# TensorE's loop of a banded-attention kernel turns at another point: from Q to PV instead of from V to the output projection

**Profile.** The page is one execution under the profiler, slowest core; times in us unless marked ns, Lnnn a source line. Parts: engine busy times, 40 slices in busy tenths (PEclk is TensorE's granted clock), DMA queues, the critical chain, the costliest instruction groups (busy, mean ns, idle before and its releaser), DMA issues.

```text
span 1962.6 us, 100352 instructions
## 1 busy us (share of the span) xinstructions
PE 1924.9 (98%) x43220; PEld 1662.7 (85%) x43220; DVE 1710.7 (87%) x2635; ACT 1077.3 (55%) x2839; POOL 774.6 (39%) x514
## 2 busy tenths in 40 slices
PE   7889999999999999999999999999999999999999
PEld 7768888888888888888888888888888888888887
DVE  8969999999999999999988888888888888888887
ACT  0045565656565565656566556565655556565654
POOL 0034344344444434444344343444444344444432
PEclk9999999999999999999999999999999999999999
DMA  9968767666766666674555555555565555656553
GB/s 390 365 158 225 218 172 197 184 188 173 202 183 176 192 188 190 171 205 135 142 157 136 157 147 145 159 139 159 137 160 144 151 153 142 161 135 159 141 142 98
DMA packets 551737, 342.20 MB, mean 174 GB/s; under 512 B 284320, under 2 KB 547360, under 8 KB 547616
## 3 DMA queue, kind: packets, MB, share of 16 engines
q1 hardware_dynamic: 551712, 341.93, 62.4%
HBM read 203.43 MB, written 67.11 MB: 138 GB/s over the span
## 4 chain that ended last, share of the span: by engine, by line
PE 88%; DVE 7%; DMA 2%; issue 2%; ACT 1%; SPq 0%; DVEq 0%; ACTq 0%
PE ring L444 75%; PE ps_o L444 10%; DMA stat_x<-in_x 2%; PE ring L455 2%; DVE prob L1025 1%; DVE res L1007 1%; DVE total L1021 1%; DVE nat_moments L822 1%; DVE oT L991 1%; DVE v_sb L985 1%; DVE score L960 1%; ACT ps_o L689 0%; DVE peak L978 0%; DVE x_turn L953 0%; DVE probT L1030 0%
## 5 line engine op out<-in xcount | busy, mean ns | idle before, releaser
L444 PE MATMUL ring<-xT,w_hi 128*128 128x512 f32 x3088 | 972.9, 396 | 0.9 <-ACT k_sb L658 0.7
L444 PEld LDWEIGHTS ring<-xT,w_hi 128*128 128x128 f32 x3088 | 561.9, 188 | 118.7 <-ACT k_sb L658 1.1
L444 PE MATMUL ring<-xT,w_lo 128*128 128x512 f32 x1544 | 607.9, 394 | 0.0
L689 ACT ACTIVATE ps_o<-score,peak 128x64 f32<-128x64 f32 x2032 | 504.9, 305 | 185.4 <-DVE oT L991 179.5
L696 ACT ACTIVATE oT<-ps_o 128x1024 fp32r<-128x1024 f32 x127 | 130.6, 1029 | 579.4 <-PE ps_o L444 579.4
L769 POOL TENSOR_TENSOR res<-res,b_out 128x1024 f32<-128x1024 f32 x128 | 308.6, 2411 | 314.9 <-DMA res<-in_x 314.8
L782 POOL CAST xT<-x_turn 128x1024 fp32r<-128x1024 f32 x127 | 132.1, 1040 | 718.9 <-PE ring L444 706.3
L444 PE MATMUL ring<-wo_hi,oT 128*128 128x256 f32 x2064 | 374.7, 277 | 1.2 <-DVE oT L999 0.6
L444 PEld LDWEIGHTS ring<-xT,w_lo 128*128 128x128 f32 x1544 | 290.4, 188 | 65.2
L444 PEld LDWEIGHTS ring<-wo_hi,oT 128*128 128x128 f32 x2064 | 321.1, 188 | 8.0 <-ACT q_sb L666 1.6
L784 POOL TENSOR_TENSOR xT<-x_turn,xT 128x1024 fp32r<-128x1024 f32 x127 | 302.6, 2383 | 10.2
(11 more groups left out here) (92 smaller groups left out, 1903.7 us busy)
## 6 DMA issues: line engine op xcount, KB each, us to landing
xr<-in_x SPq DMA_DIRECT2D x512, 128.0 KB, 3.2
res<-in_x SPq DMA_DIRECT2D x128, 512.0 KB, 4.1
out<-res SPq DMA_DIRECT2D x127, 512.0 KB, 3.1
k_swap<-k_sb SPq DMA_DIRECT2D x256, 144.0 KB, 2.4
stat_x<-in_x SPq DMA_DIRECT2D x32, 1024.0 KB, 7.3
nat_x<-in_x SPq DMA_DIRECT2D x32, 1024.0 KB, 6.0
q_swap<-q_sb SPq DMA_DIRECT2D x256, 128.0 KB, 2.3
w_in<-in_w_in_t SPq DMA_DIRECT2D x1, 768.0 KB, 7.6
```

Of the source, the lines that this page charges most:

```text
L444: return pe.matmul(o, l, r, start=start, stop=stop)
L689: last = act.activation(exps[:, n // BB, n % BB], score[:, n], ACT.Exp, bias=peak[:, n:n + 1], scale=-1.0)
```

**Timings so far.**

| what | value |
|---|---|
| time, median of 3 runs | 1962.91 us (1962.49 to 1963.32) |
| time of the profiled execution | 1964.39 us |
| its span | 1962.6 us |
| TensorE matmul busy | 1924.9 us (98%) |
| TensorE weight load busy | 1662.7 us (85%) |
| VectorE busy | 1710.7 us (87%) |
| ScalarE busy | 1077.3 us (55%) |
| GpSimd busy | 774.6 us (39%) |
| chain that ended last, TensorE's share | 88% |

**Reference program.**

```python
qkv = x2 @ w_in.T + b_in                       # x2: the normed x, 256 rows of 256 tokens
q, k, v = heads(...)                           # 4 heads of 64
scores = q k^T / sqrt(64), where |i - j| <= 16, else -inf
attn = softmax(scores)
y = (attn v) @ w_out.T + b_out
return x + y
```

**Patch.** TensorE's loop starts a step with Q(t), K(t) and the output projection of t-2, and ends it with PV(t-1); the order of the work in between is the same. Q(0) and K(0) move into the loop. The first step thus projects a pair -2 that does not exist; its result is not read, and the counts of finished projections are offset by one more pair. Q and K of pair 128, which nothing read, are gone. Behind the loop, rows of PV(127) and of the projection of 126 alternate, then the projection of 127 follows. GpSimd's last residual waits for VectorE's last transpose. VectorE's last step takes the rows of both in turn.

```diff
-            project_q(Pair(0))
-            project_k(Pair(0))
-
-            pe.wait_ge(fin_dve, DEVIATIONS[0] + 3)
             pe.wait_ge(unused_cleared, 3)
 
-            pe.wait_ge(olo_made, NONE_O)
+            pe.wait_ge(fin_dve, DEVIATIONS[0] + 1)
+            pe.wait_ge(x_wrapped, 1)
+            pe.wait_ge(stat_taken, 4 * CHUNKS)
 
             def step(t):
 
                 turned = pe.snap((t - 1).counts(2) + NONE_P)
+                project_q(t)
+                project_k(t)
+                project_out(t - 2)
                 project_v(t)
                 scores(t)
                 weigh_v(t - 1, turned)
-                project_q(t + 1)
-                project_k(t + 1)
-                project_out(t - 1)
 
 
             with pe.Fori(0, PAIRS // BODY) as turn:
                 for k in range(BODY):
                     step(Pair(k, turn))
+
+            pe.wait_ge(v_turned, (Pair(LAST) + NONE_V).counts())
+            pe.wait_ge(olo_made, (Pair(LAST - 1) + NONE_O).counts())
             for s in range(TOGETHER):
                 weigh_v(Pair(LAST), 2 * LAST + s + 1 + NONE_P, (s,))
+                project_out(Pair(LAST - 1), (s,))
             for s in range(TOGETHER):
                 project_out(Pair(LAST), (s,))
...
             def o_high_row(pair, s):
                 act.wait_ge(o_done, (pair + UNUSED).counts() + s)
-                act.wait_ge(y_done, (pair - 1 + UNUSED).counts(TOGETHER))
+
+                act.wait_ge(y_done, (pair - 1 + UNUSED_Y).over(1) * TOGETHER + s + 1)
...
             keep_q(Pair(0))
+
+            act.wait_ge(fin_dve, DEVIATIONS[0] + 3)
             keep_k(Pair(0))
...
                 if at_step(t, LAST):
-
-                    act.wait_ge(q_kept, PAIRS * KH)
-                    act.sem_inc(q_kept, KH)
                     exponent(t, 0)
...
             def residual(pair):
                 at = pair.slot(2)
+                if at_step(pair, LAST):
+
+                    pool.wait_ge(p_turned, (pair.counts()) * 2 + NONE_P)
...
                 divide_exps(t, 0)
                 o_low(t - 1)
                 divide_exps(t, 1)
-                keep_y(t - 1)
                 for s in range(TOGETHER):
+                    keep_y_row(t - 1, s)
                     o_low_row(t, s)
                 for s in range(TOGETHER):
                     keep_y_row(t, s)
```

More of the change, by code:

```diff
@@ L277, in banded_attention @@
         SWAPS = 4
-        NONE_O, NONE_Y, NONE_P, NONE_V = 2, 2, 1, 1
-        UNUSED = 1
+        NONE_O, NONE_Y, NONE_P, NONE_V, NONE_S = 2, 2, 1, 1, 1
+        UNUSED, UNUSED_Y = 1, 2
         LAST = PAIRS - 1
@@ L496, in three @@
                 return mm(o, l_lo, r_hi, start=False, stop=k == KH - 1)
-            def weights_split(pair, n):
-                if at_step(pair, 0):
-                    pe.wait_ge(fin_dve, DEVIATIONS[0] + n)
             def project_q(pair):
[L505 to L511, removed]
+                pe.wait_ge(v_turned, (pair - 1 + NONE_V).counts())
                 for m in range(KH):
@@ L515, in project_k @@
             def project_k(pair):
-                weights_split(pair, 2)
-                if later(pair - 1):
-                    pe.wait_ge(s_masked, (pair - 1).counts())
+                pe.wait_ge(s_masked, (pair - 1 + NONE_S).counts())
                 for m in range(KH):
@@ L587, in project_out @@
             def project_out(pair, rows=(0, 1)):
-                pe.wait_ge(olo_made, (pair + NONE_O).counts() + rows[0])
+                pe.wait_ge(olo_made, (pair + NONE_O).counts() + (rows[0] if at_step(pair, LAST) else 0))
                 for u in rows:
@@ L593, in project_out @@
                     else:
-                        pe.wait_ge(s_masked, pair.counts())
+                        pe.wait_ge(s_masked, (pair + NONE_S).counts())
                     for n in range(2):
@@ L694, in o_high @@
                 act.wait_ge(o_done, (pair + UNUSED).counts())
-                act.wait_ge(y_done, (pair - 1 + UNUSED).counts(TOGETHER))
+                act.wait_ge(y_done, (pair - 1 + UNUSED_Y).counts(TOGETHER))
                 act.activation(oT[:, 0].rearrange("p k (s q) -> p (k s) q", q=SEQ), ps_o[:, :, 0:SEQ],
@@ L967, in mask_and_peak_by_rows @@
                     blocks = slice(HB * s, HB * (s + 1))
-                    masked, count = ((last_masked, 1), (s_masked, pair.counts()))[s]
+                    masked, count = ((last_masked, 1), (s_masked, (pair + NONE_S).counts()))[s]
                     dve.tensor_tensor(score[:, blocks],
@@ L976, in find_peaks @@
             def find_peaks(pair):
-                dve.wait_ge(s_masked, pair.counts())
+                dve.wait_ge(s_masked, (pair + NONE_S).counts())
                 dve.tensor_reduce(peak[:], score[:], AX_X, ALU.min).then_inc(peak_found, 1)
@@ L1004, in keep_y_row @@
                 dve.wait_ge(res_made, pair.counts())
-                dve.wait_ge(y_done, (pair + UNUSED).over(1) * TOGETHER + s + 1)
+                dve.wait_ge(y_done, (pair + UNUSED_Y).over(1) * TOGETHER + s + 1)
                 y = res[:, pair.slot(2), TT // 2 * s:TT // 2 * (s + 1)].rearrange("p t c -> p (t c)")
@@ L1056, in _ @@
             low_w(0, 1)
+            dve.wait_ge(fin_dve, DEVIATIONS[0] + 2)
+            dve.sem_inc(s_masked, NONE_S)
             low_w(0, 2)
```

**Outcome.** Slower: a run takes 1.0% more time than it did.

The changed kernel is slower: 1984.51 us median (1983.35 to 1986.43) against 1963.12 us, six runs of each, a ratio of 1.0104 with a 95% interval of 1.0094 to 1.0114. That is clear of the noise, and about 1%. The profiled execution took 1983.35 us, with a span of 1981.5 us.

The account below looks back on a forecast made before the run. TensorE was taken to bound the loop at 14.28 us a pair. From 1962.9 us, +0.9 at the start, -1.5 at the end and +5.8 for the turns gave 1968.1; predicted 1968 us, range 1959 to 1982, slower 0.49.

Parts of the forecast that it names:

- That the turn would be paid, and why: TensorE's loop turn, free between output projection and V, now lies behind PV's 11 ns matmuls, with nothing queued to cover it.
- Its size: Loop turn behind PV: an estimated 0.09 us more for branch and registers, 64 times, 5.8 us.
- the switch from PV to Q: TensorE's step from PV to Q in the kernel before: shows 0.06 us; 0.09 us more was taken for the turn.
- The start: Ahead of the first PV: unread projection adds 2.7 us of matmuls, waits for K and its copy take 1.8: +0.9 us.
- The end: Behind the loop: last PV's first row need not wait for all 2.99 us of projection 126; gains half, 1.5 us.
- a lower clock: TensorE idles some 5 us near the end; slower matmuls afterwards, worth 1 or 2 us, not in the sum.
- removing the two products: Q and K of pair 128, about 5.5 us: little on the path, as projection 126 still waits for VectorE.

**Why the prediction was right in its direction and wrong in its size.**

The main cause is the turn of TensorE's loop. It now lies between PV and Q, and the trace shows TensorE loading nothing for 0.26 us there; two pairs take 28.80 instead of 28.56 us. From PV(1) to PV(125) the loop lost 14.0 of the 18.9 us between the two profiled spans. With six matmuls of the next Q between PV and the turn, and the order of work the same otherwise, that stretch took 1777.3 us, as before the change (1777.4), and the ratio to the kernel before fell from 1.0104 to 1.0021. Of the rest, 3.5 us lie at the start, nearly all of it from the unread projection, and 1.4 us at the end. The prediction said 1968 us, with 1982 as the highest; the kernel took 1984.5.

- **That the turn would be paid, and why: right.** The prediction held that the turn had been free between the output projection and V, where matmuls were queued, and would show behind PV, whose matmuls go by some 11 ns apart. With one matmul of 512 columns (0.23 us) put ahead of the turn the ratio was 1.0022, and steps with the turn were no longer than steps without it. With only the wait of Q moved ahead of the turn, and no matmul, the ratio stayed at 1.0090 and the loop still lost 11.7 us. So it is mostly queued work that hides a turn; the place of the wait is worth 2.3 us.
- **Its size: the step that failed.** The prediction put 0.09 us on a turn for the branch and the registers, called it an estimate, and took 64 of them: 5.8 us. A turn cost some 0.25 us, 0.04 of it by the place of the wait, in some 56 of the 64 turns: 14.0 us. The 0.06 us that the switch from PV to Q showed before was of a seam without a turn and told nothing of what a turn costs; no row of the kernel before showed an exposed turn. That the first turns are not paid, since VectorE sets the steps there (14.63 us in both kernels), it left out too. How the 0.25 us divide among branch, compare and registers was not measured. The Trainium skill's page "Advanced Engine Details and Errata" (section "Control Flow Timing") gives about 108 ns for a compare-and-branch; by it alone the 64 turns would cost an estimated 6.9 us, and the trace shows about twice that. The section "Engine Queue Depths" of the same page of the Trainium skill gives TensorE a queue of 64, which has room for the one or six matmuls that hid the turn; no run here shows the depth itself.
- **The start: too small.** It was put at +0.9 us, 2.7 us of matmuls less the waits behind them. The kernel before with that projection added and nothing else reached the second pair's PV 3.2 us later (1.0015 in ratio). What the forecast counted came close: 0.8 us up to the end of the first PV. It left out that the first pass through the loop has stalls of its own, which grew from 5.9 to 7.2 us, and that the work behind them then took some 1.1 us more, its first long piece at a granted clock of 0.82 instead of 0.91.
- **The end: wrong sign.** It was put at -1.5 us, with 1 or 2 us for a lower clock named but not added in. The end came 1.4 us later. Q and K of pair 128, which nothing reads, had kept TensorE busy while VectorE and ScalarE did the last softmax; without them it idled for 5.5 us, was granted 0.50 of its clock (1.2 of 2.4 GHz) from 1967 to 1972, and needed 5.1 us for work that takes 2.8 at full clock. With those two products put back, the end took 0.6 us less than in the kernel before: that is what the alternating rows gain, where 1.5 was forecast. The prediction was right that removing the two products frees next to no time on the path: PV(127) began 21.4 us behind PV(125) without them and 21.7 with them. It was wrong to add up the end without the clock that its own rows had shown.

**What to carry to other kernels.**

Turn an engine's loop behind work that is queued for about as long as the turn: here one matmul of 0.23 us hid a turn that costs 0.25 us behind small matmuls. A loop's seam can be moved by a few instructions without changing the order of the work. Before work that nothing reads is taken away, look at what it holds up: here it was the clock of the engine that does it, for the work that comes next.

**What the runs showed of the hardware that was not expected.**

A turn of TensorE's loop with 664 matmuls in its body cost some 0.25 us where it was exposed, and lengthened no step where matmuls of 0.12 or 0.23 us were queued. The first pass through that loop stalled two or three times for 1.1 to 3.6 us each; later passes did not. These stalls fall where five packets pass on the instruction queue q8 (112 to 138 us in the kernel before, 112 to 141 in the changed one). From 141 to 1960 us of the changed kernel it moves none, and the other instruction queue 15, fewer than there are turns: no fetch of code in every turn is seen.
